# Moving one output product behind the last product with v, and spare matmuls at the handover between two layers

## The edit

The output product of pair 6 no longer stands between the transposes of windows 2 and 3 of the last pair; it follows the last `pe_values`, ahead of the product of pair 7. And TensorE gets matmuls of 512 columns on weights that have been loaded, into a PSUM bank that nobody reads then: 18 behind the last output product, 9 behind the transpose of the maxima, 2 behind the first sequence's bf16 transposes, 17 behind its second int8 product and 4 behind its two groups of transposes for the next attention.

```diff
@@ pe_half
-            if out is not None:
+            if out is not None and out < HC - 2:
                 pe_last_out(e, out)
@@ run_tensor of run_attention
         run_halves(e, pe_half)
         pe_values(e, B * PAIRS - 1, PAIRS - 1)
+        pe_last_out(e, HC - 2)
         pe_last_out(e, HC - 1)
+        e.wait_ge(g['w1_act'], 1)
+        keep_at_work(e, SC[0][0], mem['w1_hi'], 18)
@@ new
+def keep_at_work(e, bank, weights, count):
+    for _ in range(count):
+        e.matmul(bank[:, :], weights[:, 0, 0, 0:P], weights[:, 0, 0, 0:512], start=True, stop=True)
@@ pe_begin
         e.transpose(T[:, 0:P], mem['top'][:, 0:1].to_broadcast([P, P]), ident[:, :]).then_inc(w['top_pe'], 1)
+        keep_at_work(e, O[1], mem['w1_hi'], 9)
@@ pe_step
         if c == 0 and inside(b + 1):
             pe_y2(e, b + 1, 1)
+            if b + 1 == 0:
+                keep_at_work(e, O[1], mem['w1_hi'], 4)
...
         if c in (2, 3) and inside(b + 2):
             pe_int8(e, b + 2, c - 2)
+        if b == FIRST + 1 and c in (1, 3):
+            keep_at_work(e, O[1], mem['w1_hi'], 2 if c == 1 else 17)
```

## What the kernel has to compute

```python
x = _layernorm(x + _L0_attn_ref(x, ...))   # windowed softmax attention, 16 heads of 64
x = _layernorm(x + _L0_ffn_ref(x, ...))    # int8: one scale for x, from the largest |x| of all tokens
x = _layernorm(x + _L1_attn_ref(x, ...))   # linear attention: elu feature map, sums over a sequence, gelu
x = _layernorm(x + _L1_ffn_ref(x, ...))    # ternary weights, low-rank part, squared relu
```

## Baseline

| what | value |
|---|---|
| time, median of 3 runs | 2966.96 us (2963.73 to 2968.0) |
| profiled execution, its own time | 2968.17 us |
| its span, mean granted clock | 2966.4 us, 0.989 |
| TensorE busy | 2873.0 us, 97% of the span |
| VectorE, ScalarE, GpSimd busy | 80%, 73%, 64% |
| granted TensorE clock, 1782 to 1790 us, 1790 to 1793, 1793 to 1799 | 0.79, 1.00, 0.63 |
| 1799 to 1818 us, 1818 to 1825, 1825 to 1830, 1830 to 1845 | 0.50, 0.73, 0.66, 1.00 |
| TensorE busy in 1793 to 1799 us, 1799 to 1806, 1806 to 1812 | 0.09, 2.24, 1.04 us |
| VectorE busy in 1818 to 1825 us, 1825 to 1830, 1830 to 1845 | 6.93 of 7, 3.12 of 5, 14.76 of 15 us |
| step from one 128x512 matmul to the next, at 0.50 and at 1.00 | 0.43 us, 0.23 us |
| 8 bf16 transposes (L1326) at 0.50 and at 1.00 | 1.03 us, 0.62 us |
| 4 int8 products (L1361) at 0.50 and at 1.00 | 1.01 us, 0.61 us |
| 16 products with v (L369, 256 columns), 1772.22 us and 1786.34 us | 2.30 us, 3.02 us |

### One profiled run, no edit

How to read it: one execution, slowest core, us unless ns; L and a number is a source line. 1 busy time by engine, 2 the same in 40 slices (tenths; PEclk the granted TensorE clock), 3 DMA queues, 4 the chain that set the end, 5 groups by cost and what they waited for, 6 DMA issues and landing times.

```text
span 2966.4 us, 60900 instructions
## 1 busy us (share of the span) xinstructions
PE 2873.0 (97%) x20655; PEld 2303.2 (78%) x20655; DVE 2366.3 (80%) x6881; ACT 2166.7 (73%) x5699; POOL 1896.8 (64%) x2486
## 2 busy tenths in 40 slices
PE   7999999999999999999999995999999999999996
PEld 5777777777777777777777774788888888888885
DVE  7888888888898798798798886777777777777775
ACT  6776776776676676676676673687888888888884
POOL 6876776776776676686686684245555555555455
PEclk9999999999999999999999997999999999999999
DMA  2000000000000000000000012000000000000000
GB/s 73 23 9 16 23 9 16 23 8 16 23 9 16 23 9 16 23 9 16 23 9 15 23 42 88 8 8 8 22 22 15 15 15 15 15 15 15 8 15 22
DMA packets 51234, 57.54 MB, mean 19 GB/s; under 512 B 3024, under 2 KB 48608, under 8 KB 50928
## 3 DMA queue, kind: packets, MB, share of 16 engines
q1 hardware_dynamic: 50352, 53.32, 5.6%
q10 hardware_dynamic: 576, 0.33, 0.0%
HBM read 36.86 MB, written 16.78 MB: 18 GB/s over the span
## 4 chain that ended last, share of the span: by engine, by line
PE 79%; ACT 9%; DVE 5%; issue 4%; POOL 3%; DMA 0%; SPq 0%; DVEq 0%; ACTq 0%; POOLq 0%
PE pj L304 17%; PE qk L369 10%; PE sc L340 9%; PE v_up L1332 7%; PE qk L384 6%; PE tp L359 5%; PE k L1332 4%; PE sc L359 4%; PE out L1423 3%; PE q L1332 3%; PE down L1423 3%; PE qk L315 2%; ACT b_y L96 2%; PE qk L322 2%; ACT b_ring L1515 2%
## 5 line engine op out<-in xcount | busy, mean ns | idle before, releaser
L735 POOL TENSOR_SCALAR a_ex<-a_ex,a_rc 128x384 f32<-128x384 f32 (+1 forms) x1024 | 537.6, 537 | 369.8 <-DVE a_rc L610 369.8
L493 ACT ACTIVATE a_ex<-a_ex,a_nm 128x384 f32<-128x384 f32 (+1 forms) x1024 | 576.0, 566 | 36.6 <-DVE a_nm L603 28.0
L603 DVE CUSTOM_DVE_ANT_0 a_ex<-sc,a_mask,a_rn 128x384 f32<-128x384 f32 (+1 forms) x1024 | 532.1, 543 | 8.1 <-PE sc L340 8.1
L1864 POOL TENSOR_TENSOR b_alo<-b_ring,b_ahi 128x512 fp32r<-128x512 f32 x128 | 169.5, 1324 | 414.3 <-DVE b_ring L1687 379.9
L499 ACT ACTIVATE a_pt<-tp 128x256 f32<-128x256 f32 (+1 forms) x512 | 222.7, 435 | 287.3 <-PE tp L359 287.3
L719 POOL TENSOR_TENSOR a_qr<-a_ra,a_rb 128x256 f32<-128x256 f32 x512 | 371.6, 737 | 84.6 <-DVE a_rb L585 84.4
L340 PE MATMUL sc<-a_kT,a_qT 64*64 64x256 f32 (+1 forms) x4096 | 307.6, 415 | 1.5 <-DVE a_nm L603 1.5
L369 PE MATMUL qk<-a_pt,a_v 128*64 128x384 f32 (+1 forms) x2048 | 304.5, 440 | 0.6 <-DVE a_pt L615 0.6
L615 DVE COPY a_pt<-sc 128x384 f32<-128x384 f32 (+1 forms) x400 | 203.8, 509 | 88.8 <-PE sc L359 83.2
L369 PEld LDWEIGHTS qk<-a_pt,a_v 128*64 128x64 f32 x2048 | 136.1, 137 | 143.1 <-issue 123.4
L584 DVE TENSOR_TENSOR a_ra<-pj,s_a_rot 128x256 f32<-128x256 f32 x512 | 213.3, 417 | 30.9 <-ACT s_a_sq L478 28.7
(11 more groups left out here) (279 smaller groups left out, 9187.4 us busy)
## 6 DMA issues: line engine op xcount, KB each, us to landing
s_res<-x SPq DMA_DIRECT2D x16, 512.0 KB, 3.9
y<-s_res SPq DMA_DIRECT2D x16, 512.0 KB, 2.9
s_y<-y SPq DMA_DIRECT2D x16, 512.0 KB, 3.9
a_xin<-x SPq DMA_DIRECT2D x15, 512.0 KB, 5.0
out<-b_y SPq DMA_DIRECT2D x15, 512.0 KB, 2.9
a_raw<-wqkv SPq DMA_DIRECT2D x6, 384.0 KB, 7.9
a_xin<-wqkv SPq DMA_DIRECT2D x8, 256.0 KB, 2.8
s_res<-wo SPq DMA_DIRECT2D x2, 512.0 KB, 4.4
```

Source lines behind the costliest of these rows:

```text
L493: e.activation(ex[h][w][:, 0:width], ex[h][w][:, 0:width], ACT.Exp, bias=nm[:, w, h:h + 1], scale=-1.0, accum_out=rs[:, w, h:h + 1]).then_ ...
L603: e.tensor_tensor_reduce(out=ex[h][w][:, 0:width], in0=SC[w % 2][h][:, 0:width], in1=mem['mask'][:, off:off + width], scale=rn[:, par, 4 * ...
L735: e.tensor_scalar(row, row, 0.0, rc[:, w, h:h + 1], ALU.add, ALU.mult).then_inc(g['exn_pool'], 1)
```

## A guess before measuring

TensorE was taken to bound most of the span, and a serial chain the handover. The terms 3.9 (move) + 0.8 (int8 part) + 0.5 (k product) = 5.2 us gave 2961.7 us, range 2958.8 to 2964.6.

## Timing with the edit

Change in run time: -0.16%.

The changed kernel takes 2960.92 us (median of 20 runs, 2959.14 to 2967.61), the kernel before 2966.28 us (median of 20, 2962.21 to 2969.51): a ratio of 0.9984 with a 95% interval of 0.9978 to 0.9991, 5.4 us in the medians. It is faster, by just under 0.2%. The profiled execution had a span of 2958.3 us with a mean granted clock of 0.994 (before 2966.4 us and 0.989), so that pair of executions is 8.1 us apart, more than the medians.

A forecast was written before the change was run, and what follows sets the result against it.

The forecast's parts named there:

- What the move removes: Last pair of the attention: window 3's transposes start near 1780.9 us, last output product near 1785.95 instead of 1790.05, 4.1 us saved.
- the term of 3.9 us: Handover: gain counted for moving pair 6's output product, 4.1 us lowered since the clock may still fall somewhere.
- The residual's load keeps up: End of the attention: the residual's load hangs on VectorE's same copy and moves along by about as much.
- If the clock then stays up: After 18 spare matmuls cover 4.2 of 7.18 us idleness: bf16 transposes 0.62 instead of 1.03 us, first int8 product 0.61 instead of 1.01.
- The 0.8 us that the prediction took from the int8 part: Start of the layers: faster bf16 transposes and first int8 product save 0.8 us, the rest of the chain unchanged.
- The 0.5 us for a faster k product near 1825 us: Layers, near 1825 to 1830 us: VectorE has idleness, a faster k product might give up to 1.4 us; 0.5 counted.
- the 1.3 us counted for the spare matmuls: Start of the layers: 0.8 us from bf16 transposes and first int8 product, plus 0.5 us from the k product.
- the overrun: Feared: spare matmuls run at 1.2 GHz, 17 at 0.43 us overrun their 6.5 us gap, 9 overrun theirs; slower given 0.04.
- Half clock at another place: Feared: later stretches fall to half clock at other places, which with the overrun could eat the whole gain and more.
- the 2973 us that were feared: Whole kernel: time if spare matmuls overrun their gaps and later stretches fall to half clock; slower given 0.04.

## Review

### Why the prediction came out, and which of its steps did not

**The main cause of the faster time is the moved output product.** With that move alone the kernel took 2963.22 us against 2966.12, ratio 0.9987 (0.9978 to 0.9995); with the spare matmuls alone 2966.84 us, ratio 1.0000 (0.9992 to 1.0009); with both 2960.92 us against 2966.28, ratio 0.9984 (0.9978 to 0.9991). The spare matmuls with the move (0.9984) and without it (1.0000) say the same. In every profiled execution with the move the stage from the transposes of window 2 to the residual's addition took 7.64 to 7.71 us (five executions), in every one without it 10.46 to 11.82 us (three).

**What the move removes: right, with its size read from one execution.** The prediction let the transposes of window 3 start when ScalarE's copy frees their bank, and so moved the product with v forward by 4.2 us and the last output product by 4.1. Measured from the transposes of window 2, the product with v came 6.53 - 2.47 = 4.06 us sooner, the last output product 3.92 us and the residual's addition 4.01 us. Two waits make up 2.69 us of it: 2.34 us for pair 6's low part became 0.34 us for ScalarE's copy, and 0.69 us of waiting for ScalarE's evacuation is now filled with pair 6's product. The remaining 1.3 us go with the clock: in the profile that the prediction read, the 2.34 us wait had been followed by the half clock (0.79 granted over 1782 to 1790 us), and the product with v took 3.02 us instead of 2.37 (the prediction counted 2.30 for it at the full clock, where every timeline has 2.37). In another execution of the same unaltered kernel the clock stayed at 1.00, the stage took 10.46 us, and the move is worth 2.75 us there. So the term of 3.9 us was the gain over one execution, not over all: 4.0 us where the clock falls in the old order, 2.75 where it does not. The timed 2.9 us of the move alone lies between, with an interval of 1.5 to 6.5 us. With the move the clock was at 1.00 in this stretch in all five executions.

**The residual's load keeps up: right.** It was issued 2.68 us behind the transposes of window 2 instead of 6.74, and the addition waited for TensorE.

**"If the clock then stays up" behind the spare matmuls: it did not.** The 18 spare matmuls cover 4.25 us, and in the 3.08 us that follow TensorE is idle; 0.64 was the granted clock of the next four microseconds, and the 9 matmuls behind the maxima took 3.50 us. The 0.8 us that the prediction took from the int8 part, which is the time from the transpose of the maxima to the first int8 sum, came in full in one execution (6.52 instead of 7.32 us), since the clock was back at 2.4 GHz before the int8 products, and hardly in the next (7.17 us), where it was not. All four executions with 18 spare matmuls had the gap and the fall behind it; with 30 instead of 18, and more behind the maxima too, the wait was 0.37 us, the clock was at 1.00 from 1782 to 1819 us and the part took 6.34 us. That makes the gap the likely cause of the fall, from one execution and with both additions together. The Trainium skill, in TensorE: Matmul & The Clock Gate, section HAM oscillation — how this bites in real kernels, describes this pattern: a wait between stretches of matmuls puts the engine back at half clock, so that the next stretch starts slow. The trace agrees with it behind the wait of 3.08 us, in four executions of four, and only in part behind a shorter one: the wait of 2.34 us for pair 6's low part was followed by the half clock in two executions and by the full clock in one. The Trainium skill, in the same page, section What's actually happening, says that the monitor behind the clock runs freely and is not reset by a kernel, so that one kernel can change its clock at different places from run to run; two executions of the unaltered kernel before, 11.72 and 10.46 us in one stage, agree with that.

**The 0.5 us for a faster k product near 1825 us: wrong in sign where the spare matmuls keep the clock up ahead of it.** The prediction expected that they might let this product, the second of the layers, run at the full clock. Between the first profiles of the two kernels 1.21 us did appear there (from the first int8 sum to the second k sum 22.26 instead of 23.47 us), but the unaltered kernel before took 22.20 us in its other execution, and the changed kernel 23.51. The eight profiles sort by the products just before, the first k and v, for which VectorE makes TensorE wait afterwards. Where spare matmuls had kept the clock up for them (in the kernel with the spare matmuls alone, in the changed kernel's second execution, and with all gaps filled) they were done early, the wait behind them was 2.55 to 2.64 us, and the second k product ran at half clock: 23.50 to 23.52 us in all three. Where they ran mostly at half clock, that wait was at most 1.17 us, and the second product ran at the full clock in four of five: 22.19 to 22.30 us. In the fifth, the first profile of the kernel before, it ran at half clock behind a wait of only 0.61 us, so the long wait is not the only way there. VectorE sets the pace while the first products run (its first k sum came 18.22 to 18.30 us behind the first int8 sum in all eight), so their speed bought nothing; the second stands on the path, and there 1.3 us were lost against the four. That is more than the 0.15 to 0.9 us won before it, and fits the ratio of 1.0000 of the spare matmuls alone.

**What the prediction left out.** Behind that point the first profiles of the two kernels differ by another 1.60 us, from the second k sum to the first low weights, and by 1.48 us from there to the first store of the output, though the change touches neither part. Both steps are stretches at half clock that the one execution had and the other had not or had shorter. The first part is 46.1 to 46.2 us long in five executions, among them one of the changed kernel, and 43.7 to 44.6 in three; the granted clock over the whole part was 0.87 to 0.89 in the five, and 0.92 (44.6 us), 0.94 (44.0 us) and 0.96 (43.7 us) in the three. The stretch table shows where the first two profiles differ in it, the kernel before first and the changed one behind it (both stretches start within a 1.2 us wait for VectorE, the second one 0.7 us closer to its end):

```profile
1860.00:1873.00 13.00, 11.97 (x38) 7.31 (x38) 6.01 (x14) 8.64 (x13) 0.00 (x0) 0.74 0.01 1
```

```profile
1856.00:1869.00 13.00, 12.64 (x46) 8.03 (x47) 7.66 (x16) 8.42 (x12) 0.54 (x1) 0.87 0.00 0
```

38 matmul records against 46 in 13 us, at a granted clock of 0.74 against 0.87. The second part is 211.6 to 211.8 us long in four and 210.2 in four; it was short in the kernel with only the first 18 spare matmuls and long in the one with the most. TensorE's timeline shows what lies in the step, the kernel before first and the changed kernel behind it:

```profile
1968.99 1.12 PE L1326 MATMUL q<-s_ident,b_y 128*128 128x128 f32 x4 [2.92 <-DVE b_ring L1696]
```

```profile
1962.67 0.66 PE L1334 MATMUL q<-s_ident,b_y 128*128 128x128 f32 x4 [2.90 <-DVE b_ring L1708]
```

The same wait, 2.92 and 2.90 us; four transposes behind it take 1.12 us in one and 0.66 in the other. All three executions without any spare matmul had the long one, and four of five with some had the short one; that is too few to rule out that something in the program shifts the odds, and it stays open.

**The sum.** 5.2 us were forecast and 5.4 measured (2961.7 and 2960.92 us; from the 2966.96 us that the forecast started from it is 6.0), and the forecast of just under 0.2% held. The agreement is better than its parts, and that is luck: by the stages the move gives 2.75 to 4.0 us, and the 1.3 us counted for the spare matmuls can't be told from nothing, since they shortened the part up to the first int8 sum by 0.15 to 0.89 us, gave it back at the second k product in two of three executions and, alone, left the time where it was. What the rest of the 5.4 us is, the timed runs do not resolve; the changed kernel timed again gave 3.5 us (ratio 0.9988, 0.9979 to 0.9996). Of what was feared, the overrun did not come: behind the 9, 2, 17 and 4 spare matmuls TensorE still waited 0.29, 0.68, 3.10 and 0.58 us for other engines. Half clock at another place did come, at the second k product, but it cost 1.3 us and was far from making the 2973 us that were feared.

### What to carry to other kernels

When an in-order engine waits for a slow producer at a place where ready work stands behind it, move the late product behind that work, best into a wait that comes later: here a 2.34 us wait became 0.34 and a 0.69 us wait was filled. Price a move with the product's length at both clocks, from two executions if they are to be had, because the same wait may or may not be followed by half clock: here one of 2.34 us was in two executions of three. Ask of spare matmuls whether the work that they speed is on the critical path, whether they fill the gap to its end, and whether work that is done early lengthens the next wait. Here they brought nothing that could be measured: the next wait grew from about 1.0 to 2.6 us, and the product behind it, which counted, ran at half clock. And profile the unaltered kernel a second time before a difference between two profiles is put down to a change: two steps of 1.3 us each, one ahead of the residual's addition and one up to the second k sum, lay between two executions of the very same kernel here.

### What the runs showed of the hardware

- A wait of TensorE of 2.34 us was followed by the half clock in two executions out of three, one of 2.55 to 2.64 us ahead of the second k product in three out of three, one of 2.9 us far behind the handover in four out of eight, and one of 3.08 us ahead of the transpose of the maxima in four out of four. Between executions with and without such a fall the stage differed by 1.2 to 1.6 us where TensorE set the pace. Two executions of one program differ by such steps; the stage from the transposes of window 2 to the addition, with the move and without a fall in it, repeated within 0.1 us.
- Back to back, 128x512 matmuls followed each other every 0.43 us at 1.2 GHz and every 0.23 us at 2.4 GHz (18 took 4.25 us, the last one's own length among them). The Trainium skill, in TensorE: Matmul & The Clock Gate, section Wait — 56ns, not 53.3ns?, gives 426.7 and 215.7 ns for 512 columns; the first agrees with this trace, the second is below its 0.23 us, and the measurement decides here.
- 178 matmuls between 1782 and 1819 us, many of them spare, went with a granted clock of 1.00 over 37 us, and the clock still fell at the next wait, of 2.64 us.
